# The ramp of a two-layer kernel in another order: conversions by halves, scan work later on TensorE, a cast on ScalarE, six dummy products

## The chip, the cores and the metric

The kernel runs on the 8 NeuronCores of one Trainium2 chip. Each core takes two of the sixteen graphs and shares nothing with the others. The metric is the time on the device in microseconds, that of the slowest core.

Each core has five engines, each with a queue of its own that it works through in order: TensorE (PE, matrix products), VectorE (DVE), ScalarE (ACT), GpSimd (POOL) and SyncE (SP, which here issues transfers). They meet only at semaphores: an instruction can wait until a counter has reached a value, and raises one when it is done.

## The reference, cut to what matters

`x` is (16, 512, 128), `adj` (16, 512, 512) of whole numbers 0 to 4. There are two residual layers.

```
# layer 1: a relational graph layer on the normalised x
masks = (adj[None] == [1, 2, 3, 4]).astype(f32)
h = einsum('rbnm,bmd->rbnd', masks, layernorm(x))
x = x + einsum('rbnd,rdo->bno', h, weight) + bias

# layer 2: thirty steps on the normalised x
def step(h):
    h = h + 0.01 * tanh(h)
    h = silu(h)
    h = layernorm(h) * ln_w + ln_b
    return h @ W.T + b
h = layernorm(x)
for _ in range(30): h = step(h)
x = x + h
```

Within a graph's rows, the thirty steps of layer 2 depend on one another; rows do not.

## The kernel before

**Tiling.** Each core has 2 graphs of 512 rows, 4 tiles of 128 rows each. Two tiles form a chunk, so there are 4 chunks (0 and 1 of the first graph, 2 and 3 of the second) of 128 partitions x 256 elements. An adjacency is loaded in halves of 128 x 512 whole numbers, two for each chunk.

**Layer 1, the ramp.** For each chunk: ScalarE turns the adjacency into bf16 (`convert`, L396); VectorE makes four masks from it (`compare`, L496, for chunks 0 and 1; `compare_all`, L503, for 2 and 3). VectorE normalises x (`normalise_x`, L476) and splits it into two f16 parts, high and low (`split_x`, L484 and L487). TensorE sums high and low part over the masks, relation by relation (`sum_masks`, L313, 8 products of 256 columns for a relation); ScalarE copies each sum out of PSUM (`copy_h`, L401); TensorE multiplies with the relation's weights (`times_weights`, L323; each f32 product is two records in the trace). VectorE adds the result and the bias to x (`add_x`, L517; `add_gnn_bias`, L510) and takes statistics; GpSimd raises the variance to the power -0.5 (`graph_rstd2`, L260); VectorE writes the start value of the scan (`normalise_h`, L527, called h0). The relations' sums share four PSUM banks, so a chunk's sums for a relation wait for the copy of the chunk before. Small work on the second layer's bias is done by `finish_w`, `split_bias` and `next_part`.

**Layer 2, the scan.** A step of a chunk is: tanh (ACT, L412), u (DVE, L602), silu of u (ACT, L417) for the statistics (DVE, L459), the variance (DVE, L621, or POOL, L269) and its power (POOL, L273); beside them the transpose of u (PE, `turn`, L336), silu of the transpose (ACT, L422), the product with the weights (PE, `product`, L345); then the result is scaled in PSUM (DVE, `scale`, L615) and a bias product is added (PE, `bias`, L354). The four chunks are interleaved.

**What sets the order.** All of it is written by hand. The ramp, with the first step of each chunk mixed in, is a list of calls on each engine. Then `run_scan` goes through a table `ORDER`, one round after another; a table `DONE` says how many steps of each stage a chunk has already done when the table takes over. A tuple in `DONE` holds one number for each chunk. The rounds' order is the same before and after the change; only `DONE` differs.

**Dummy products.** At the start TensorE runs `WARM_UP` = 12 products of ones over 512 columns into a PSUM bank that nobody reads (L330).

**Transfers.** SyncE issues, in this order: x of the first graph in two halves, adjacency of chunks 0 and 1 in four, x of the second graph, graph weights, constants, adjacency of chunks 2 and 3.

Of the kernel before, what the change touches and what calls it, by code (L numbers as in the profile page):

```python
# [5 lines left out]
ALU = mybir.AluOpType  # L6
ACT = mybir.ActivationFunctionType
# [11 lines left out]
SPLIT_SCALE = 4096.0  # L19
# [25 lines left out]
    "tanh": (2, 1, 1, 0), "u": (2, 1, 1, 0), "silu": (1, 1, 1, 0), "stats": (1, 1, 1, 0), "var": (1, 1, 1, 0),  # L45
    "rstd": (1, 1, 1, 0), "turn": (1, 1, 0, 0), "silu_T": (1, 1, 0, 0), "product": (1, 1, 0, 0),
    "scale": (1, 1, 0, 0), "bias": (1, 0, 0, 0),
# [8 lines left out]
def build(nc, x, adj_t, gnn_weight, columns, rows, out):  # L56
# [18 lines left out]
    with ExitStack() as ctx:  # L75
# [169 lines left out]
        def _(pool):  # L245
# [41 lines left out]
        def _(pe):  # L287
# [40 lines left out]
            pe.wait_ge(s_ones, 3)  # L328
            for _ in range(WARM_UP):
                nc.tensor.matmul(warm_ps, ones3[:, :], ones3[:, :].unsqueeze(1).broadcast_to([P, T, P]),  # L330
                                 start=True, stop=True)
# [24 lines left out]

            for half in range(HALVES):
                for r in range(R):
                    sum_masks(0, r, [half])
# [10 lines left out]
            step_turn(0, 0)  # L370
# [3 lines left out]
            step_product(0, 0)  # L374
            for r in range(1, R):
                sum_masks(3, r, range(HALVES))
            step_turn(1, 0)
            step_bias(0, 0)
            for r in range(R):
                times_weights(3, r)  # L380
            step_product(1, 0)
            run_scan("pe", {"turn": step_turn, "product": step_product, "bias": step_bias})

        @block.scalar
        def _(act):
# [5 lines left out]
            def convert(c):  # L391

                for half in range(HALVES):
                    own = slice(half * HT, (half + 1) * HT)
                    act.wait_ge(s_adj[c][half], 16)
                    nc.scalar.activation(adjT[:, c, own], adj_in[:, c, own], ACT.Identity).then_inc(s_conv[c], 1)  # L396
# [41 lines left out]
            step_tanh(1, 0)  # L438
            step_silu(1, 0)
            copy_h(3, 1)  # L440
# [3 lines left out]
            step_tanh(0, 1)  # L444
# [227 lines left out]
```

## Time and profile before

| | us |
|---|---|
| median of 3 runs | 172.02 |
| their range | 171.5 to 172.09 |
| the profiled execution | 172.37 |
| its span, slowest core (core 1) | 170.6 |
| span of the fastest core | 169.0 |
| VectorE busy, core 1 | 155.1 (91%) |
| TensorE busy | 145.9 (86%) |
| ScalarE busy | 132.3 (78%) |
| GpSimd busy | 104.1 (61%) |

The span goes from the first to the last instruction of a core; the time of the execution holds 1.8 us more. Times in the trace count from the span's start. The first adjacency lands near 6.7 us, the scan's table takes over near 35 us, and a round of the four chunks then takes about 4.4 us. "Busy" adds durations, and in a full queue an instruction starts a little before the one ahead of it ends. "[0.59 <-POOL rstd L260]" behind a row means that the engine stood idle 0.59 us before it, and what ended that.

### The profile page before, as it was taken

The numbers are of one execution on the slowest core, as the hardware profiler recorded it, in microseconds if no ns is written. First come the engines' busy times: TensorE is split into PE (matmuls) and PEld (weight loads), VectorE is DVE, ScalarE is ACT, GpSimd is POOL, SyncE is SP. The second block draws the span as 40 slices with busy tenths as digits, with TensorE's granted clock in tenths as the row PEclk, the third lists the DMA queues.
The fourth block names the chain that finished last, engine by engine and source line by source line (L and its number), as shares of the span: only waits on it lengthen the run. The fifth ranks groups of instructions, "written<-read, shape, count | busy, mean of one in ns | idle before, by whom it ended". The sixth has DMA issues, their size and how long they took to land.

```text
span 170.6 us, 3394 instructions; the slowest of 8 cores (169.0 to 170.6 us)
## 1 busy us (share of the span) xinstructions
PE 145.9 (86%) x1048; PEld 116.8 (68%) x1048; DVE 155.1 (91%) x507; ACT 132.3 (78%) x386; POOL 104.1 (61%) x193
## 2 busy tenths in 40 slices
PE   6799979869888888888888998888888889888881
PEld 2379869757776776777777777777677677777750
DVE  2799976878999999999999999999999999999992
ACT  3458332567899999999999999999999999999960
POOL 1202333445777777777777777777777777777751
PEclk9999999987999999999999999999999999999999
DMA  4991000000000000000000000000000000000002
GB/s 78 284 299 66 2 0 0 4 2 0 0 0 6 2 0 0 0 4 0 2 2 4 0 0 0 0 4 0 2 0 0 6 0 0 0 8 0 0 31 92
DMA packets 2708, 3.82 MB, mean 22 GB/s; under 512 B 385, under 2 KB 1538, under 8 KB 2690
## 3 DMA queue, kind: packets, MB, share of 16 engines
q1 hardware_dynamic: 2688, 3.61, 7.2%
q8 instruction: 8, 0.13, 0.3%
q14 instruction: 10, 0.08, 0.2%
q10 hardware_dynamic: 2, 0.00, 0.0%
HBM read 3.08 MB, written 0.52 MB: 21 GB/s over the span
## 4 chain that ended last, share of the span: by engine, by line
DVE 74%; PE 9%; issue 6%; POOL 3%; DMA 3%; ACT 2%; SPq 0%; POOLq 0%; DVEq 0%
DVE psum L615 28%; DVE stats L459 23%; DVE u L602 16%; PE psum L313 4%; DMA adj_in<-adj_t 3%; PE psum L323 2%; POOL rstd L260 2%; PE psum L345 2%; DVE var L621 1%; POOL rstd L273 1%; PE psum L336 1%; ACT tanh_out L412 1%; DVE h L527 1%; DVE x L510 1%; DVE masks L496 1%
## 5 line engine op out<-in xcount | busy, mean ns | idle before, releaser
L273 POOL TENSOR_TENSOR rstd<-var,minus_half 128x2 f32<-128x2 f32 x120 | 83.8, 698 | 40.3 <-DVE var L621 35.3
L345 PE MATMUL psum<-w,vT 128*128 128x128 f32 x480 | 78.0, 286 | 0.5 <-ACT vT L422 0.5
L345 PEld LDWEIGHTS psum<-w,vT 128*128 128x128 f32 x480 | 63.6, 193 | 5.5 <-ACT vT L422 1.4
L336 PE MATMUL psum<-consts,u 128*128 128x128 f32 x240 | 49.3, 289 | 17.3 <-DVE u L602 17.3
L615 DVE TENSOR_TENSOR psum<-psum,rstd 128x256 f32<-128x256 f32 x120 | 51.5, 429 | 1.1 <-POOL rstd L273 0.8
L459 DVE BATCH_NORM_STATS2 stats<-v 128x6 f32<-128x256 f32 x120 | 50.9, 424 | 1.3 <-ACT v L417 1.3
L422 ACT ACTIVATE vT<-psum 128x256 f32<-128x256 f32 x120 | 45.9, 383 | 7.6 <-PE psum L336 1.7
L417 ACT ACTIVATE v<-u 128x256 f32<-128x256 f32 x120 | 49.6, 413 | 2.5 <-DVE u L602 2.5
L412 ACT ACTIVATE tanh_out<-psum 128x256 f32<-128x256 f32 x116 | 44.2, 381 | 6.8 <-PE psum L354 6.0
L336 PEld LDWEIGHTS psum<-consts,u 128*128 128x128 f32 x240 | 27.5, 143 | 30.5 <-DVE u L602 30.0
L602 DVE SCALAR_TENSOR_TENSOR u<-tanh_out,psum 128x256 f32<-128x256 f32 x116 | 47.2, 407 | 0.3
L354 PE MATMUL psum<-bias,ones 128*128 128x256 bf16 x120 | 33.7, 281 | 1.5 <-DVE psum L615 1.5
L354 PEld LDWEIGHTS psum<-bias,ones 128*128 128x128 bf16 x120 | 11.8, 98 | 6.6 <-DVE psum L615 2.5
L269 POOL TENSOR_SCALAR var<-stats 128x2 f32<-128x2 f32 x60 | 13.0, 217 | 3.1 <-DVE stats L459 3.0
L313 PE MATMUL psum<-masks,x_hi 128*128 128x256 f16 x64 | 12.2, 273 | 1.3 <-DVE masks L496 1.3
L313 PE MATMUL psum<-masks,x_lo 128*128 128x256 f16 x64 | 12.2, 273 | 0.0
L621 DVE TENSOR_SCALAR var<-stats 128x2 f32<-128x2 f32 x60 | 10.2, 169 | 2.1
L260 POOL TENSOR_TENSOR rstd<-var,minus_half 128x2 f32<-128x2 f32 x4 | 4.6, 1160 | 8.6 <-DVE var L464 8.6
L401 ACT ACTIVATE hT<-psum 128x256 f32<-128x256 f32 x16 | 5.6, 380 | 5.1 <-PE psum L313 5.0
L254 POOL TENSOR_TENSOR rstd<-var,minus_half 128x2 f32<-128x2 f32 x4 | 2.7, 695 | 10.4 <-DVE var L464 10.4
L396 ACT ACTIVATE adjT<-adj_in 128x512 bf16<-128x512 int32 x8 | 5.0, 630 | 5.0 <-DMA adj_in<-adj_t 4.7
L313 PEld LDWEIGHTS psum<-masks,x_hi 128*128 128x128 f16 x64 | 6.0, 98 | 3.3 <-DVE masks L496 2.5
(41 smaller groups left out, 61.3 us busy)
## 6 DMA issues: line engine op xcount, KB each, us to landing
adj_in<-adj_t SPq DMA_DIRECT2D x8, 256.0 KB, 6.3
x<-x SPq DMA_DIRECT2D x4, 128.0 KB, 5.4
out<-x SPq DMA_DIRECT2D x4, 128.0 KB, 1.9
wg<-gnn_weight SPq DMA_DIRECT2D x1, 256.0 KB, 6.8
consts<-columns SPq DMA_DIRECT2D x1, 193.0 KB, 6.5
bias<-part SPq DMA_DIRECT2D x3, 0.2 KB, 1.6
ffn_bias<-rows ACTq DMA_DIRECT2D x1, 0.5 KB
```

Source lines behind the costliest of these rows:

```text
L269: nc.gpsimd.tensor_scalar(var[:, c], stats[:, c, :, 2], D * EPS, None, ALU.add).then_inc(s_var[c], 1)
L273: nc.gpsimd.tensor_tensor(rstd[:, c], var[:, c], minus_half[:, 0:TPC], ALU.pow)\
L313: last = nc.tensor.matmul(hT_ps[r], part_of_x[:, b, i, :], masks[:, c, r, i, :], start=(i == 0 and part_of_x is x_hi), stop=(i == T - 1 an ...
L336: last = nc.tensor.transpose(uT_ps[c][:, t, :], u[:, c, t, :], ident)
L345: last = nc.tensor.matmul(h_ps[c][:, t, :], vT[:, c, t, :], w2[:, :], start=(t == 0), stop=(t == TPC - 1))
L354: nc.tensor.matmul(h_ps[c], ones3[:, :], bias3[:, :].unsqueeze(1).broadcast_to([P, TPC, D]), start=False, stop=True, skip_group_check=True ...
L412: nc.scalar.activation(tanh_out[:, c], src, ACT.Tanh).then_inc(s_tanh[c], 1)
L417: nc.scalar.activation(v[:, c], u[:, c], ACT.Silu).then_inc(s_v[c], 1)
L422: nc.scalar.activation(vT[:, c], uT_ps[c], ACT.Silu).then_inc(s_vT[c], 1)
L459: return nc.vector.bn_stats(st.rearrange("p t s -> p (t s)"), src.rearrange("p t d -> p d t"))
L602: nc.vector.scalar_tensor_tensor(out=u[:, c], in0=tanh_out[:, c], scalar=TANH_SHARE, in1=h0[:, c] if step == 0 else h_ps[c], op0=ALU.mult, ...
L615: nc.vector.tensor_tensor(h_ps[c], h_ps[c], over_features(rstd[:, c]), ALU.mult)\
```

## The change

It touches the ramp's calls on four engines, and `DONE`. SyncE's order stays.

- ScalarE: `convert` takes one half at a time, and the conversions of chunks 2 and 3 stand between copies of h. The high part of the first graph's x is made here (`high_part`), from the same f32 values; VectorE makes only its low part.
- VectorE: `compare` can take some of the relations, and normalising the second half of x stands between the two pairs. `add_gnn_bias(0)` stands ahead of `finish_w`; the splitting of the bias is one block behind `add_x(0)`; the compares of chunk 3 stand behind `normalise_h(0)`; the first steps are in another order.
- TensorE: see the rows below. Six dummy products follow `step_product(1, 0)`.
- GpSimd: the second normalisation's powers stand earlier among the scan's first ones.
- `DONE` is lower for chunk 0's tanh and u and for chunk 1's silu_T and scale, and higher for chunk 2's turn.

```diff
-    "tanh": (2, 1, 1, 0), "u": (2, 1, 1, 0), "silu": (1, 1, 1, 0), ...
-    "rstd": (1, 1, 1, 0), "turn": (1, 1, 0, 0), "silu_T": (1, 1, 0, 0), "product": (1, 1, 0, 0),
-    "scale": (1, 1, 0, 0), "bias": (1, 0, 0, 0),
+    "tanh": (1, 1, 1, 0), "u": (1, 1, 1, 0), "silu": (1, 1, 1, 0), ...
+    "rstd": (1, 1, 1, 0), "turn": (1, 1, 1, 0), "silu_T": (1, 0, 0, 0), "product": (1, 1, 0, 0),
+    "scale": (1, 0, 0, 0), "bias": (1, 0, 0, 0),
...
 GpSimd
             graph_rstd2(0)
+            graph_rstd2(1)
             step_rstd(0, 0)
-            graph_rstd2(1)
             graph_rstd2(2)
             step_rstd(1, 0)
+            graph_rstd2(3)
             step_var(2, 0)
             step_rstd(2, 0)
-            graph_rstd2(3)
...
 TensorE
-            step_turn(0, 0)
             sum_masks(3, 0, range(HALVES))
             for r in range(R):
                 times_weights(2, r)
-            step_product(0, 0)
+            step_turn(0, 0)
             for r in range(1, R):
                 sum_masks(3, r, range(HALVES))
+            times_weights(3, 0)
+            times_weights(3, 1)
+            step_product(0, 0)
+            times_weights(3, 2)
+            times_weights(3, 3)
             step_turn(1, 0)
+            step_turn(2, 0)
             step_bias(0, 0)
-            for r in range(R):
-                times_weights(3, r)
             step_product(1, 0)
+            keep_clock(6)
...
 ScalarE
+            def high_part(half):
+                own = slice(half * HT, (half + 1) * HT)
+                act.wait_ge(s_xn, half + 1)
+                nc.scalar.activation(x_hi[:, 0, own], xn[:, 0, own], ACT.Identity,
+                                     scale=SPLIT_SCALE).then_inc(s_hi, 1)
-            convert(0)
-            convert(1)
+            high_part(0)
+            convert(0, 0)
+            convert(0, 1)
+            high_part(1)
+            convert(1, 0)
+            convert(1, 1)
             for r in range(R):
                 copy_h(0, r)
-            convert(2)
-            convert(3)
-            for r in range(R):
-                copy_h(1, r)
+            convert(2, 0)
+            copy_h(1, 0)
+            convert(2, 1)
+            copy_h(1, 1)
+            copy_h(1, 2)
+            convert(3, 0)
+            copy_h(1, 3)
+            convert(3, 1)
...
 VectorE
             normalise_x(0, 0)
             stats_of_x(0, 1)
             split_x(0, 0)
-            compare(0, 0)
+            compare(0, 0, [0, 1])
             normalise_x(0, 1)
+            compare(0, 0, [2, 3])
             split_x(0, 1)
             compare(0, 1)
...
+            add_gnn_bias(0)
             finish_w()
-            add_gnn_bias(0)
+            add_x(0)
             split_bias(0)
-            add_x(0)
             split_bias(1)
-            compare_all(3, [0])
             next_part(1)
...
             normalise_h(0)
-            add_gnn_bias(1)
+            compare_all(3, range(R))
```

In the rows below `hT` and `wg` are the copied sums and the graph weights, `consts<-u` is a turn, `w,vT` a product of the scan, `bias,ones` its bias product.

TensorE, from the graph weights' products of chunk 1 (y1) to the scan's table, before:

```order
L323 MATMUL psum<-wg,hT 128x128 x8
L336 MATMUL psum<-consts,u 128x128 x2
L313 MATMUL psum<-masks,x_hi 128x256 x2
...
L323 MATMUL psum<-wg,hT 128x128 x8
L345 MATMUL psum<-w,vT 128x128 x2
...
L336 MATMUL psum<-consts,u 128x128 x2
L354 MATMUL psum<-bias,ones 128x256
L323 MATMUL psum<-wg,hT 128x128 x8
L345 MATMUL psum<-w,vT 128x128 x2
L336 MATMUL psum<-consts,u 128x128 x4
```

The same place now:

```order
L323 MATMUL psum<-wg,hT 128x128 x8
L338 MATMUL psum<-consts,u 128x128 x2
L313 MATMUL psum<-masks,x_hi 128x256 x2
...
L323 MATMUL psum<-wg,hT 128x128 x4
L347 MATMUL psum<-w,vT 128x128 x2
L323 MATMUL psum<-wg,hT 128x128 x4
L338 MATMUL psum<-consts,u 128x128 x4
L356 MATMUL psum<-bias,ones 128x256
L347 MATMUL psum<-w,vT 128x128 x2
L331 MATMUL psum<-ones 128x512 x6
L338 MATMUL psum<-consts,u 128x128 x2
```

The first turn has moved behind y2, turn and bias product that stood ahead of the last graph product (y3) stand behind it, and six dummy products stand ahead of the table's first turn.

VectorE, at the end of the ramp, from the statistics ahead of h0(3), before (`h` is h0):

```order
L459 BN_STATS st<-x 128x6
L464 TENSOR_SCALAR var<-st 128x2
L615 TENSOR_TENSOR psum<-psum,rstd 128x256
L527 TENSOR_SCALAR h<-x,st,rstd 128x128 x2
L602 SCALAR_TENSOR_TENSOR u<-tanh_out,h 128x256
L459 BN_STATS stats<-v 128x6
L621 TENSOR_SCALAR var<-stats 128x2
```

And now:

```order
L479 BN_STATS st<-x 128x6
L484 TENSOR_SCALAR var<-st 128x2
L479 BN_STATS stats<-v 128x6
L548 TENSOR_SCALAR h<-x,st,rstd 128x128 x2
L619 SCALAR_TENSOR_TENSOR u<-tanh_out,psum 128x256
L632 TENSOR_TENSOR psum<-psum,rstd 128x256
L619 SCALAR_TENSOR_TENSOR u<-tanh_out,h 128x256
L479 BN_STATS stats<-v 128x6
L638 TENSOR_SCALAR var<-stats 128x2
```

Between h0(3) and the first u of chunk 3 (`u<-tanh_out,h`) there now stand chunk 0's u of step 1 and chunk 1's scale.

VectorE, behind x1's first addition (`add_x(0)`), before:

```order
L553 TENSOR_TENSOR rest<-bias,part 1x128
L503 TENSOR_SCALAR masks<-adjT 128x1024
L559 CAST part<-rest 1x128
L503 TENSOR_SCALAR masks<-adjT 128x1024
L553 TENSOR_TENSOR rest<-rest,part 1x128
L503 TENSOR_SCALAR masks<-adjT 128x1024
L559 CAST part<-rest 1x128
L503 TENSOR_SCALAR masks<-adjT 128x1024
L527 TENSOR_SCALAR h<-x,st,rstd 128x128 x2
```

And now:

```order
L570 CAST part<-bias 1x128
L574 TENSOR_TENSOR rest<-bias,part 1x128
L580 CAST part<-rest 1x128
L574 TENSOR_TENSOR rest<-rest,part 1x128
L580 CAST part<-rest 1x128
L548 TENSOR_SCALAR h<-x,st,rstd 128x128 x2
L524 TENSOR_SCALAR masks<-adjT 128x1024 x4
```

The four compares of chunk 3 have moved from ahead of h0(0) to behind it.

## Rows read from the trace of the kernel before

**Rows 1.** The page's chain that ended last, shares of the span by engine

```profile
DVE 74%; PE 9%; issue 6%; POOL 3%; DMA 3%; ACT 2%; SPq 0%; POOLq 0%; DVEq 0%
```

**Rows 2.** Spans and mean granted clock by core: two of the eight

```profile
core 1: 170.6 us, clock 0.989
core 4: 170.0 us, clock 0.991
```

**Rows 3.** Stretch 36.5 to 41, busy by engine, then PEclk: core 1, then core 4

```profile
36.50:41.00 4.50, 4.49 (x26) 3.85 (x25) 3.88 (x12) 2.90 (x10) 3.10 (x6) 0.62 0.01 2
36.50:41.00 4.50, 3.85 (x27) 3.10 (x28) 4.43 (x16) 3.99 (x13) 3.19 (x6) 1.00 0.01 2
```

**Rows 4.** Timeline of PE, core 1: start, us, line, records, idle before

```profile
9.82 0.39 PE L313 MATMUL psum<-masks,x_hi 128*128 128x256 f16 x2 [0.19 <-DVE masks L496]
...
20.99 1.95 PE L323 MATMUL psum<-wg,hT 128*128 128x128 f32 x16
...
24.06 0.44 PE L336 MATMUL psum<-consts,u 128*128 128x128 f32 x2 [1.12 <-DVE u L602]
...
25.21 1.95 PE L323 MATMUL psum<-wg,hT 128*128 128x128 f32 x16
26.99 0.61 PE L345 MATMUL psum<-w,vT 128*128 128x128 f32 x4
...
30.06 0.38 PE L336 MATMUL psum<-consts,u 128*128 128x128 f32 x2
...
30.39 2.12 PE L323 MATMUL psum<-wg,hT 128*128 128x128 f32 x16
...
36.20 0.44 PE L336 MATMUL psum<-consts,u 128*128 128x128 f32 x2 [1.27 <-DVE u L602]
```

**Rows 5.** Timeline of DVE, core 1, end of the ramp

```profile
32.75 0.41 DVE L517 TENSOR_TENSOR x<-psum,x 128x256 f32<-128x256 f32 x1
...
34.63 0.60 DVE L527 TENSOR_SCALAR h<-x,st,rstd 128x128 f32<-128x128 f32 x2 [0.46 <-POOL rstd L260]
35.72 0.42 DVE L602 SCALAR_TENSOR_TENSOR u<-tanh_out,h 128x256 f32<-128x256 f32 x1 [0.48 <-ACT tanh_out L412]
36.06 0.43 DVE L459 BATCH_NORM_STATS2 stats<-v 128x6 f32<-128x256 f32 x1
```

**Rows 6.** Timeline of DVE, var of the scan: core 1 twice, then core 4

```profile
36.52 0.17 DVE L621 TENSOR_SCALAR var<-stats 128x2 f32<-128x2 f32 x1
...
41.94 0.17 DVE L621 TENSOR_SCALAR var<-stats 128x2 f32<-128x2 f32 x1
...
36.88 0.17 DVE L621 TENSOR_SCALAR var<-stats 128x2 f32<-128x2 f32 x1
...
41.29 0.17 DVE L621 TENSOR_SCALAR var<-stats 128x2 f32<-128x2 f32 x1
```

**Rows 7.** Timeline of DVE, core 1, around the first masks

```profile
6.54 0.29 DVE L484 TENSOR_SCALAR x_hi<-xn 128x256 f16<-128x256 f32 x1
...
7.36 0.90 DVE L496 TENSOR_SCALAR masks<-adjT 128x512 f16<-128x512 bf16 x4
...
9.48 2.51 DVE L496 TENSOR_SCALAR masks<-adjT 128x512 f16<-128x512 bf16 x12
```

**Rows 8.** Timeline of ACT, core 1, then the page's group of silu

```profile
31.37 0.37 ACT L401 ACTIVATE hT<-psum 128x256 f32<-128x256 f32 x1
...
L417 ACT ACTIVATE v<-u 128x256 f32<-128x256 f32 x120 | 49.6, 413 | 2.5 <-DVE u L602 2.5
```

**Rows 9.** Timelines of POOL and DVE, core 1, the powers and the last compare

```profile
19.96 2.47 POOL L260 TENSOR_TENSOR rstd<-var,minus_half 128x2 f32<-128x2 f32 x1 [5.99 <-DVE var L464]
...
33.91 0.69 POOL L260 TENSOR_TENSOR rstd<-var,minus_half 128x2 f32<-128x2 f32 x1
...
21.47 0.41 DVE L503 TENSOR_SCALAR masks<-adjT 128x1024 f16<-128x1024 bf16 x1
```

**Rows 10.** Timeline of PE, core 1, the dummy products at the start

```profile
1.33 5.24 PE L330 MATMUL psum<-ones 128*128 128x512 bf16 x12 [1.33 <-DVE ones L455]
```

More of the change, by code:

```diff
@@ L44 @@
 DONE = {
-    "tanh": (2, 1, 1, 0), "u": (2, 1, 1, 0), "silu": (1, 1, 1, 0), "stats": (1, 1, 1, 0), "var": (1, 1, 1, 0),
-    "rstd": (1, 1, 1, 0), "turn": (1, 1, 0, 0), "silu_T": (1, 1, 0, 0), "product": (1, 1, 0, 0),
-    "scale": (1, 1, 0, 0), "bias": (1, 0, 0, 0),
+    "tanh": (1, 1, 1, 0), "u": (1, 1, 1, 0), "silu": (1, 1, 1, 0), "stats": (1, 1, 1, 0), "var": (1, 1, 1, 0),
+    "rstd": (1, 1, 1, 0), "turn": (1, 1, 1, 0), "silu_T": (1, 0, 0, 0), "product": (1, 1, 0, 0),
+    "scale": (1, 0, 0, 0), "bias": (1, 0, 0, 0),
 }
@@ L326, in times_weights, with keep_clock @@
                     last.then_inc(s_y, 1)
[L328 to L331, printed above, removed]
+            def keep_clock(count):
+                for _ in range(count):
+                    nc.tensor.matmul(warm_ps, ones3[:, :], ones3[:, :].unsqueeze(1).broadcast_to([P, T, P]),
+                                     start=True, stop=True)
             def step_turn(c, step):
@@ L355, in step_bias @@
                                  start=False, stop=True, skip_group_check=True).then_inc(s_h[c], 1)
+            pe.wait_ge(s_ones, 3)
+            keep_clock(WARM_UP)
             for half in range(HALVES):
@@ L389, in _, with convert @@
             nc.scalar.activation(warm[:, :], warm[:, :], ACT.Silu).then_inc(s_warm, 1)
[L391 to L396, printed above, removed]
+            def convert(c, half):
+                own = slice(half * HT, (half + 1) * HT)
+                act.wait_ge(s_adj[c][half], 16)
+                nc.scalar.activation(adjT[:, c, own], adj_in[:, c, own], ACT.Identity).then_inc(s_conv[c], 1)
+            def high_part(half):
+                own = slice(half * HT, (half + 1) * HT)
+                act.wait_ge(s_xn, half + 1)
+                nc.scalar.activation(x_hi[:, 0, own], xn[:, 0, own], ACT.Identity,
+                                     scale=SPLIT_SCALE).then_inc(s_hi, 1)
             def copy_h(c, r):
@@ L438, in _ @@
             step_tanh(1, 0)
+            copy_h(3, 1)
             step_silu(1, 0)
-            copy_h(3, 1)
             copy_h(3, 2)
@@ L482, in split_x @@
                 own = slice(half * HT, (half + 1) * HT)
-                dve.wait_ge(s_xn, b * HALVES + half + 1)
-                nc.vector.tensor_scalar(x_hi[:, b, own], xn[:, b, own], SPLIT_SCALE, None, ALU.mult)\
-                    .then_inc(s_hi, 1)
+                if b > 0:
+                    dve.wait_ge(s_xn, b * HALVES + half + 1)
+                    nc.vector.tensor_scalar(x_hi[:, b, own], xn[:, b, own], SPLIT_SCALE, None, ALU.mult)\
+                        .then_inc(s_hi, 1)
                 dve.wait_ge(s_hi, b * HALVES + half + 1)
@@ L489, in split_x, with compare @@
                     .then_inc(s_lo, 1)
-            def compare(c, half):
+            def compare(c, half, relations=range(R)):
                 dve.wait_ge(s_conv[c], half + 1)
                 own = slice(half * HT, (half + 1) * HT)
-                for r in range(R):
+                for r in relations:
                     nc.vector.tensor_scalar(masks[:, c, r, own], adjT[:, c, own], float(r + 1), None,
@@ L624, in _ @@
             step_u(0, 0)
+            add_x(1)
             step_stats(0, 0)
             step_var(0, 0)
-            add_x(1)
+            add_gnn_bias(1)
             normalise_h(1)
-            step_scale(0, 0)
             add_x(2)
             step_u(1, 0)
+            normalise_h(2)
             step_stats(1, 0)
             step_var(1, 0)
-            normalise_h(2)
             step_u(2, 0)
-            step_u(0, 1)
+            step_scale(0, 0)
+            add_x(3)
             step_stats(2, 0)
-            add_x(3)
-            step_scale(1, 0)
             normalise_h(3)
```

5 lines of the change are left out of this document (removed).

## The prediction, made before the changed kernel had run

> **What bounds the kernel now.** I read the chain of waits first: VectorE holds 74% of it [rows 1]. So the end is the time at which VectorE's queue gets full plus the work that is then left in it, and a change of the ramp is worth what it takes off the idle places and the work ahead of that point. Next the spans by core: the slowest is core 1, core 4 is 0.6 us behind it [rows 2]. Then the granted clock by core in the stretch 36.5 to 41: cores 0, 1 and 7 show 0.62, the other five 1.00 [rows 3]. Last the timelines of the ramp. "Chunk 3, step 0" is written (3,0).
>
> Two things set the point at which VectorE gets full. **One** is the chain of chunk 3. TensorE works almost without a break from 7.7 until the last product with the graph weights of chunk 3 (y3); from there add_x(3), statistics, GpSimd's power, h0(3) on VectorE, tanh and u(3,0). On core 1 y3 begins at 30.39 and ends at 32.51 [rows 4], h0(3) starts at 34.63, and before u(3,0) at 35.72 stands VectorE's last wait of the ramp [rows 5]. **The other** is the clock: TensorE stood idle 1.27 us before 36.20 [rows 4], then ran at half clock on three cores. What that costs is read between two var instructions two rounds apart: 36.52 to 41.94 on core 1, 5.42 us, and 36.88 to 41.29 on core 4, 4.41 us [rows 6]. So the low clock costs 1.0 us, and on core 4 it costs nothing. Beyond 42 us there is no wait on either.
>
> **The change, part by part.**
>
> *High part of the first x on ScalarE.* VectorE loses two casts of 0.29 us each, 0.33 with the wait for the result behind each [rows 7]. ScalarE takes them: no such row is in the trace. The nearest is silu of the same size from SBUF, 413 ns, and the copy of that size out of PSUM, 0.37 [rows 8]; I take 0.42, and 0.6 as the upper bound, which would cost 0.2 of the 0.28 found below. The first lies in ScalarE's wait for the adjacency, so it costs nothing; with the conversions late by that load anyway, VectorE's first compare still starts at 7.36 [rows 7]. The second stands behind two conversions and waits for xn of half 1, now behind two compares: 7.36 + 2 x 0.20 (12 compares took 2.51 [rows 7], 0.2 each in the queue) is 7.77, xn ends at 8.37, the high part at 8.82. Two compares cover most of that, the low part goes 8.86 to 9.20, then the compares of half 1 start, 0.28 earlier than the 9.48 of before. TensorE waited for exactly these at 9.82 [rows 4], so all its later work comes 0.28 earlier, as the rows show it queued from there to 20.99. Behind ScalarE's new wait stand the conversions of chunk 1: the first is done near 9.4 and wanted near 10.8.
>
> *Conversions by halves among the copies of h.* ScalarE's queue was idle before and after these blocks; a copy now waits for one conversion at most (four casts of 128x512 lie there, each longer than the 0.37 of a copy). The products with the weights of chunk 1 come 5 us later. Nothing.
>
> *TensorE's order.* Before: from turn(0,0) at 24.06 to the end of y3: turn and one relation of masks 1.15, y2 1.78, product(0,0) and three relations 3.07, turn(1,0) and bias(0,0) 0.33, y3 2.12; sum 8.45, that is 32.51 [rows 4]. Ahead of it y1 begins at 20.99 and takes 1.79 as y2 does, so TensorE could go on at 22.78; it waited for u(0,0) until 24.06. Now one relation of masks (0.88) and y2 (1.78) stand ahead of that turn, and turn(1,0) and bias(0,0) behind y3. So 22.78 - 0.28 = 22.50; plus 0.88, 1.78, turn 0.22, three relations 2.62, y3 and product(0,0) 1.78 + 0.45, last result 0.17: y3 ends at **30.40, 2.1 us earlier**. The 2.12 of before held a wait of 0.17 for the copy at 31.37 [rows 8]; that copy still stands behind tanh(2,0), for which I get 29.0, so the copy ends near 29.6 and is wanted at 29.9.
>
> *VectorE's order.* compare_all(3) now stands behind h0(0), and h0(0) behind GpSimd's power: a new wait, with the masks of chunk 3 queued behind it and TensorE behind them from 22.5. On core 1 that power took 2.47 us, 19.96 to 22.43, while VectorE ran the four compares, the last until 21.88; later ones took 0.69 [rows 9]. Now it starts near 19.1 beside five small operations of the bias. If it still takes 2.47, h0(0) starts at 21.6 and the first mask is there at 22.6: 0.15 too late. If it takes 0.69, nothing is late. I take a cost of 0.1. The split operations of the bias, which now wait for one another, lie in the same wait of VectorE for that power and cost nothing.
>
> On this the Trainium skill (page "SBUF — State Buffer", practical consequences) says that VectorE and GpSimd share a pair of ports under an exclusive lock, which VectorE's fast-mode casts and comparisons take, and that the loser is blocked whole. The row of 2.47 agrees. By that rule the power is short in the new order and the step costs 0 in place of 0.15. The same section lets an operation with two SBUF inputs block a reading GpSimd, which speaks against the second bias addition near 25.3, beside the power of (0,0); its result is wanted at 29.7 only.
>
> *From y3 to a full queue.* Before, add_x(3) began 0.24 after y3, since VectorE was busy, and h0(3) 1.88 after it. Now VectorE waits there: 30.43 + 1.88 = 32.31. h0(3) takes 0.52 of queue. Behind it now stand u(0,1) and scale(1,0), together 0.65 (0.34 is what an operation of 0.42 takes in the queue [rows 5]); they cover the tanh of chunk 3, for which VectorE had lost 35.72 - 34.63 - 0.52 = 0.57. u(3,0) starts at 33.48, 2.24 earlier, and from there both orders hold the same work.
>
> *Six dummy products*, behind product(1,0), ahead of turn(0,1). Twelve like them took 5.24 at the start [rows 10], 0.42 each, which is the 1.2 GHz level; at 2.4 GHz 0.21 each, 1.3 in all. TensorE is through with product(1,0) near 31.6 and u(0,1) comes near 33.4, so they lie in a hole of 1.8 and cost nothing. They leave TensorE with no idle place as long as the 1.27 ahead of the fall. I take it that the clock stays up.
>
> *GpSimd's order*: the moved entries each wait for later results. Nothing.
>
> **Sum.** The ramp gives 2.24, less 0.1 for the first power, near 2.1; bounds 1.7 (power and copy both late) and 2.4. The clock gives 1.0 on core 1, nothing on core 4. Core 1: 170.6 - 1.0 - 2.1 = 167.5; core 4: 170.0 - 2.1 = 167.9, now the slowest. The profiled execution was 172.37 with a span of 170.6, so 1.8 lies around it: 169.7. The median of the runs is 0.35 lower, 169.3 on its scale. I say **169.5**, since small waits on second semaphores are not in the walk.
>
> **Rivals.**
> 1. *The clock still falls*, on the slowest core, in or after the hole that the dummies fill. For it: the fall came on three cores of eight, so its moment is chance. Against: the idle place is nearly closed. Price 1.0 as in [rows 6], and dummies at 0.42 each need 2.5 where 1.8 is free, 0.7 more at most: 170.5 to 171.2, say 170.8.
> 2. *ScalarE's queue holds y3.* The last copy of chunk 3 stands behind tanh(2,0), that behind h0(2) and a power. In the trace this cost 0.17; my slack is 0.3. If h0(2) is 1 us late it costs 0.7: 170.2.
> 3. *The ramp's gain is given back*: VectorE meets scale(1,0), scale(2,0) and the turns behind the dummies unready and waits there instead. The change then does only the clock's part; core 4 stays at 170.0, the time at 171.5. Against: I find each operand ready by 0.2 us or more.
> 4. *Slower: the rounds don't close.* Entering the scan with chunk 0 further back could leave one hole in each round where the trace has none. At 2.5 us of gain over 28 rounds it decides from 0.09 us a round; at 0.15 the time is 169.5 + 4.2 = 173.7. Against: after the low clock on core 1, three holes closed within one round.
>
> **How the numbers follow.** Forecast 0.64 (168.8 to 170.0), rival 1 0.12, rival 2 0.12, rival 3 0.08, rival 4 0.04. To leave out two in ten I take 168.7 to 170.9. Half a per cent of 172.02, about what a measurement here can tell from no change, is 0.86 us: faster is below 171.16. That holds the forecast, rivals 1 and 2: 0.88. Rival 3 is the same, 0.08; rival 4 slower, 0.04.
>
> **What would show it.** y3 ending near 30.4 on core 1 with its adjacency as late as here; the first power of the second normalisation under 1 us; h0(3) near 32.3 and no wait on VectorE behind it; a granted clock of 1.00 on all cores up to 160; dummies 0.21 apart; VectorE's waits for h0 shorter in sum. Wrong is the forecast if TensorE has a wait of over 0.3 between 10 and 30, if a clock of 0.5 stands anywhere in 28 to 45, or if VectorE idles beyond 36.

## The result and the profile after

| | before | after |
|---|---|---|
| median, us | 171.93 | 169.41 |
| lowest to highest of 4 runs | 171.5 to 172.09 | 169.2 to 172.48 |
| ratio after/before, 95% interval | | 0.9854 [0.9833, 0.9874] |

The change takes 1.5% off, 2.5 us. The forecast was 169.5. The ratios, and the counts of cores below, leave out the executions that are over 1.5% above the fastest of their kernel or have one die slower than the other; the medians hold all of them.

The execution that was profiled took 172.48 because one core, core 0, was late: its first adjacency landed 2 to 3 us later than on the others. So I read the steps on cores 1 and 4, on which the prediction was worked out. The spans:

```profile
core 0: 170.7 us, clock 0.988
core 1: 167.3 us, clock 0.997
core 4: 167.1 us, clock 0.996
```

The other five lie between 166.7 and 167.5. Against [rows 2], core 1 lost 3.3 us and core 4 2.9. Of core 1's 3.3, 0.45 is not the change's: its adjacency came that much earlier in this execution. The granted clock in 40 slices, and the page's chain of waits (both of core 0):

```profile
PEclk9969999999999999999999999999999999999999
DVE 71%; PE 14%; issue 6%; DMA 4%; POOL 1%; SPq 0%; POOLq 0%; ACT 0%; DVEq 0%
```

VectorE still holds the chain. Beside it stand TensorE and, on this core, the late load (DMA 4%); ScalarE is gone from it and GpSimd nearly so. The one low slice is the late start of core 0. The windows 33 to 37, 37 to 41 and 41 to 45 show a granted clock of 1.00 on all eight cores; here are two of them on core 1 (columns: window, length, TensorE busy, instructions, granted clock, DMA share, GB/s). [Rows 3] showed 0.62 on core 1.

```profile
core 1: us, PE busy (x), PEclk, DMA share, GB/s
33.00:37.00 4.00, 3.80 (x28) 1.00 0.01 2
37.00:41.00 4.00, 3.46 (x27) 1.00 0.00 0
```

**TensorE**, timeline of core 1 (start, duration, engine, line, operation, count, idle time before). Behind the first row it has no wait until 33.02; y3 is now two groups of eight, and the dummies run 0.22 apart:

```profile
7.26 0.39 PE L313 MATMUL psum<-masks,x_hi 128*128 128x256 f16 x2 [0.89 <-DVE masks L517]
...
27.63 1.06 PE L323 MATMUL psum<-wg,hT 128*128 128x128 f32 x8
28.53 0.61 PE L347 MATMUL psum<-w,vT 128*128 128x128 f32 x4
28.97 1.06 PE L323 MATMUL psum<-wg,hT 128*128 128x128 f32 x8
...
31.27 1.46 PE L331 MATMUL psum<-ones 128*128 128x512 bf16 x6
33.02 0.44 PE L338 MATMUL psum<-consts,u 128*128 128x128 f32 x2 [0.29 <-DVE u L619]
```

y3 ends at 28.97 + 1.06 = 30.03, before at 32.51 [rows 4]. The adjacency came earlier here (first product 7.26, before 7.71), so compare from that product: 22.77 us to the end of y3 now, 24.80 before. The gain to there is 2.03. The idle 1.27 ahead of turn(0,1) [rows 4] is 0.29.

**VectorE**, same core:

```profile
30.14 0.42 DVE L538 TENSOR_TENSOR x<-psum,x 128x256 f32<-128x256 f32 x1 [0.53 <-PE psum L323]
...
32.03 0.60 DVE L548 TENSOR_SCALAR h<-x,st,rstd 128x128 f32<-128x128 f32 x2 [0.47 <-POOL rstd L260]
32.55 0.42 DVE L619 SCALAR_TENSOR_TENSOR u<-tanh_out,psum 128x256 f32<-128x256 f32 x1
32.88 0.43 DVE L632 TENSOR_TENSOR psum<-psum,rstd 128x256 f32<-128x256 f32 x1
33.22 0.42 DVE L619 SCALAR_TENSOR_TENSOR u<-tanh_out,h 128x256 f32<-128x256 f32 x1
```

h0(3) starts 1.89 after add_x(3) and is VectorE's last wait of the ramp; u(3,0) at 33.22 has none, where [rows 5] had 0.48. No wait stands behind it until 160. Over the eight cores the median start of u(3,0) went from 35.40 to 33.22 (here without the late core 0), and from u(3,0) on VectorE needs 128.3 to 128.5 us to its first wait for the last power of the scan in both kernels, 129.4 on the three cores of before whose clock fell. So a ramp is compared by its u(3,0).

**GpSimd**, core 4: the first power of the second normalisation, 2.47 before [rows 9], and the end of the ramp, where chunk 3's power (L260) stands ahead of (2,0)'s variance and power:

```profile
18.84 0.69 POOL L260 TENSOR_TENSOR rstd<-var,minus_half 128x2 f32<-128x2 f32 x1 [5.46 <-DVE var L484]
...
31.36 0.69 POOL L260 TENSOR_TENSOR rstd<-var,minus_half 128x2 f32<-128x2 f32 x1 [2.04 <-DVE var L484]
32.02 0.22 POOL L269 TENSOR_SCALAR var<-stats 128x2 f32<-128x2 f32 x1
32.32 0.71 POOL L273 TENSOR_TENSOR rstd<-var,minus_half 128x2 f32<-128x2 f32 x1
```

**Core 4 gained more than the steps of core 1.** Its u(3,0) went from 36.08 to 33.27, 2.81 us, with no fall of the clock in it; the rows of before and after:

```profile
36.08 0.43 DVE L602 SCALAR_TENSOR_TENSOR u<-tanh_out,h 128x256 f32<-128x256 f32 x1 [0.48 <-ACT tanh_out L412]
33.27 0.41 DVE L619 SCALAR_TENSOR_TENSOR u<-tanh_out,h 128x256 f32<-128x256 f32 x1
```

Before, its TensorE stood here:

```profile
17.15 0.46 PE L292 MATMUL psum<-wT_scaled,centre 128*128 128x128 f32 x2 [0.85 <-ACT hT L401]
```

and ScalarE's timeline of before on that core names the reason: the copies of chunk 1's h stood behind all four conversions of chunks 2 and 3, which waited for their adjacency:

```profile
13.30 2.62 ACT L396 ACTIVATE adjT<-adj_in 128x512 bf16<-128x512 int32 x4 [1.86 <-DMA adj_in<-adj_t]
15.82 1.19 ACT L401 ACTIVATE hT<-psum 128x256 f32<-128x256 f32 x4
```

After, the conversions alternate with the copies, and TensorE has no wait there:

```profile
12.83 0.63 ACT L403 ACTIVATE adjT<-adj_in 128x512 bf16<-128x512 int32 x1 [1.26 <-DMA adj_in<-adj_t]
13.36 0.37 ACT L415 ACTIVATE hT<-psum 128x256 f32<-128x256 f32 x1
13.63 0.62 ACT L403 ACTIVATE adjT<-adj_in 128x512 bf16<-128x512 int32 x1
```

This wait was there before on seven of eight cores (0.24 on core 0, 0.38, 0.47, 0.85, 0.30, 0.67 and 0.35 on cores 2 to 7). Core 1, on which I walked the ramp, was the one without it. After, only core 6 shows it, with 0.29. The other profiled executions agree: with the old conversions (before, runs 2 and 11) a wait of 0.16 or more stands here on 21 of 24 cores, with the new ones (after and the other ten runs) on 7 of 88.

On core 4 the second half's masks came at 9.22, 0.12 later than the 9.10 of before. The forecast gain of 2.24 minus the 0.28 of that step, minus 0.12, plus 0.85 is 2.69; measured 2.81. Most of the rest is the measure of the wait: in a full queue the next product starts 1.79 behind the start of y0 (14.35), here it started 2.80 behind it, so the delay was 1.01 and the sum is 2.85.

### The profile page after: what moved, and what is told of

It reads as the page before. It is cut to its first block, busy times and chain, and to the rows that moved or that the text cites. A ratio compares the mean times of both kernels' runs of the same rounds, so it can differ in the third digit from the quotient of the medians.

```text
span 170.7 us, 3406 instructions; the slowest of 8 cores (166.7 to 170.7 us)
## 1 busy us (share of the span) xinstructions
PE 146.6 (86%) x1054; PEld 116.8 (68%) x1054; DVE 154.2 (90%) x505; ACT 133.0 (78%) x388; POOL 103.0 (60%) x193
## 4 chain that ended last, share of the span: by engine, by line
DVE 71%; PE 14%; issue 6%; DMA 4%; POOL 1%; SPq 0%; POOLq 0%; ACT 0%; DVEq 0%
DVE psum L632 29%; DVE stats L479 23%; DVE u L619 16%; PE psum L313 9%; PE psum L323 4%; DMA adj_in<-adj_t 4%; DVE var L638 1%; POOL rstd L273 1%; SPq L215 0%; POOLq L75 0%; POOL rstd L260 0%; ACT adjT L403 0%; PE psum L347 0%; DVE st L479 0%; POOL var L269 0%
## 5 line engine op out<-in xcount | busy, mean ns | idle before, releaser
L273 POOL TENSOR_TENSOR rstd<-var,minus_half 128x2 f32<-128x2 f32 x120 | 84.2, 702 | 36.7 <-DVE var L638 31.7
L347 PE MATMUL psum<-w,vT 128*128 128x128 f32 x480 | 77.0, 283 | 0.1
L347 PEld LDWEIGHTS psum<-w,vT 128*128 128x128 f32 x480 | 62.8, 191 | 5.0 <-ACT vT L436 0.6
L356 PE MATMUL psum<-bias,ones 128*128 128x256 bf16 x120 | 33.3, 278 | 1.5 <-DVE psum L632 1.5
L313 PE MATMUL psum<-masks,x_hi 128*128 128x256 f16 x64 | 13.3, 291 | 2.9 <-DVE masks L517 2.9
L313 PE MATMUL psum<-masks,x_lo 128*128 128x256 f16 x64 | 13.2, 291 | 0.0
L260 POOL TENSOR_TENSOR rstd<-var,minus_half 128x2 f32<-128x2 f32 x4 | 3.0, 752 | 14.2 <-DVE var L484 14.2
L415 ACT ACTIVATE hT<-psum 128x256 f32<-128x256 f32 x16 | 6.1, 382 | 6.4 <-PE psum L313 6.3
L254 POOL TENSOR_TENSOR rstd<-var,minus_half 128x2 f32<-128x2 f32 x4 | 2.9, 732 | 11.6 <-DVE var L484 11.6
L313 PEld LDWEIGHTS psum<-masks,x_hi 128*128 128x128 f16 x64 | 6.5, 104 | 4.9 <-DVE masks L517 3.6
L323 PE MATMUL psum<-wg,hT 128*128 128x128 f32 x64 | 8.0, 275 | 0.0
```

Of the source, the lines that this page charges most:

```text
L273: nc.gpsimd.tensor_tensor(rstd[:, c], var[:, c], minus_half[:, 0:TPC], ALU.pow)\
L313: last = nc.tensor.matmul(hT_ps[r], part_of_x[:, b, i, :], masks[:, c, r, i, :], start=(i == 0 and part_of_x is x_hi), stop=(i == T - 1 an ...
L323: last = nc.tensor.matmul(y_ps[c][:, t, :], hT[:, c, r, t * P:(t + 1) * P], wg[:, r, :], start=(r == 0 and t == 0), stop=(r == R - 1 and t ...
L347: last = nc.tensor.matmul(h_ps[c][:, t, :], vT[:, c, t, :], w2[:, :], start=(t == 0), stop=(t == TPC - 1))
L356: nc.tensor.matmul(h_ps[c], ones3[:, :], bias3[:, :].unsqueeze(1).broadcast_to([P, TPC, D]), start=False, stop=True, skip_group_check=True ...
```

## The experiments

My theory after the result: VectorE fills up 2 to 2.5 us earlier because y3 comes earlier and stands behind no wait; the dummies keep the clock; the other moves only give the waiting engines work. The rivals: one part does all of it, or the clock alone does. Diffs are against the kernel after unless said. "Median core" is the median span over all cores and executions of a kernel, undisturbed by a late load on one core: 169.5 before, 167.2 after. The runs were made in three sessions on different chips, each with the kernel before (171.82 to 172.39) but without the kernel after, so a few tenths between 169.41 and a run's median are not shown by the medians alone.

| kernel | median us | ratio to before [95%] | median core |
|---|---|---|---|
| 1 without the dummies | 170.24 | 0.9863 [0.9803, 0.9923] | 167.1 |
| 3 compares ahead of h0(0) | 169.12 | 0.981 [0.9754, 0.9867] | 167.0 |
| 4 turn(0,0) early | 169.35 | 0.9836 [0.9778, 0.9894] | 167.1 |
| 5 both of these | 169.91 | 0.9878 [0.9834, 0.9923] | 167.6 |
| 6 y3 behind product, turn, bias | 170.5 | 0.9917 [0.9875, 0.9959] | 168.2 |
| 2 before, with dummies | 172.09 | 0.999 [0.9962, 1.0018] | 169.5 |
| 7 second high part on VectorE | 169.93 | 0.9853 [0.982, 0.9886] | 167.5 |
| 8 y3 ahead of product(0,0) | 169.3 | 0.9821 [0.9792, 0.985] | 167.0 |
| 9 compares beside the power | 169.32 | 0.9856 [0.9836, 0.9876] | 167.0 |
| 10 VectorE's tail as before | 170.76 | 0.9937 [0.9924, 0.9951] | 168.6 |
| 11 before, with the new tail | 174.13 | 1.0145 [1.0111, 1.018] | 171.5 |
| 12 compares first, y3 first | 169.24 | 0.9849 [0.9833, 0.9865] | 167.0 |

**1. Without the dummies.**

```diff
-            keep_clock(6)
```

> The changed kernel without the six dummy products. My theory (the dummies keep the clock up): TensorE then stands idle some 1.7 us ahead of the table's first turn, more than the 1.27 us of the kernel before, so the granted clock falls to half on most cores near 35 to 38 us and VectorE gets holes worth about 1.0 us: 170.3 to 170.5 against 169.4. Rival (the dummies are idle filling, the gain is the ramp's alone): no fall, or one that costs nothing, 169.4.

The median core is as fast as with them, so the dummies cost nothing. The slowest core is not: two cores of the profiled execution show half clock from 33.4 on, the other six 1.00. Windows 33 to 37 of core 3, and its TensorE at the start of it:

```profile
33.00:37.00 4.00, 4.00 (x22) 0.57 0.01 2
```

```profile
32.95 0.44 PE L338 MATMUL psum<-consts,u 128*128 128x128 f32 x2 [1.59 <-DVE u L618]
33.22 0.91 PE L347 MATMUL psum<-w,vT 128*128 128x128 f32 x4
```

The products go from 0.61 to 0.91 and then 1.06, and VectorE gets waits of 0.41, 0.20 and 0.18 behind them. The time is up 0.8 us. The intervals of the two ratios overlap, but the clocks leave little doubt: 10 of 40 cores have a mean clock of 0.986 or less here (their spans are 167.5 to 168.8), against 1 of 232 in the kernel after and runs 3, 4, 8, 9 and 12, which keep the dummies, and that one had a late first load and ended at 169.1.

**2. The same dummies in the kernel before**, behind its product(1,0) (diff against before).

```diff
             step_product(1, 0)
+            for _ in range(6):
+                nc.tensor.matmul(warm_ps, ones3[:, :], ones3[:, :].unsqueeze(1).broadcast_to([P, T, P]),
+                                 start=True, stop=True)
```

> The kernel before with the six dummy products behind product(1,0), nothing else. If the low clock is worth 1.0 us on the cores that show it and the slowest core is one of them in most runs, the time falls to the next core without it, 0.3 to 0.6 us: 171.3 to 171.6 against 171.9. Rival: there is no room in TensorE's queue (it idles 1.27 us, the dummies need 1.3), so they delay the turn of chunk 3 and the time is 172 or more.

No core of the profiled execution falls to half clock (before: three; over all executions of this run 3 of 96 cores have a mean clock of 0.983 or less), yet the time is the same within the interval. So the clock alone does not make the change. One reason is that its fall is rare: in the three sessions only 15 of 312 cores of the kernel before show the 0.989 of the fallen cores (another 5, at 0.979 to 0.981, fit a late first load), and the 23 of 39 executions without any such core have a median of 171.71 where all have 171.85. The clock is worth about 0.1 us in the median. Rival 3 of the prediction falls by the rows of VectorE above: u(3,0) is 2.2 earlier and no wait gives it back.

**3. The compares of chunk 3 ahead of h0(0)**, behind the splitting of the bias.

```diff
-            normalise_h(0)
             compare_all(3, range(R))
+            normalise_h(0)
```

> The changed kernel with the four compares of chunk 3 ahead of h0(0) again, as one block. If the fast compares block GpSimd's power, it takes about 2.3 us again in place of 0.69 and h0(0) comes 1.3 to 1.9 us later. Theory of the prediction: TensorE has work until the turn of (0,0) and nothing later moves: 169.4 to 169.6. Rival (this move is where the ramp's gain comes from): 170.5 or more.

**4. turn(0,0) where it was**, ahead of the first masks of chunk 3.

```diff
+            step_turn(0, 0)
             sum_masks(3, 0, range(HALVES))
             for r in range(R):
                 times_weights(2, r)
-            step_turn(0, 0)
```

> The changed kernel with turn(0,0) ahead of the first masks of chunk 3 on TensorE again. The prediction put most of the gain (1.3 of 2.1 us) on moving this turn: by that 170.5. Rival: u(0,0) is now ready at 22.2 us, as VectorE makes h0(0) before the compares, so the turn no longer waits there: 169.4 to 169.5. Then turn and compares each do the work that the other does.

**5. Both**, the two diffs above together.

> The changed kernel with both undone: compares of chunk 3 ahead of h0(0), and turn(0,0) ahead of chunk 3's first masks. If each of the two alone covers for the other, this one costs more than the sum of the two single ones: TensorE waits about 0.6 to 1.0 us for u(0,0), 170.0 to 170.4. Rival: costs as the single ones do, 169.5.

Neither alone costs anything: with the compares early, u(0,0) comes 0.6 later, but TensorE has a relation of masks and y2 ahead of its turn; with the turn early, u(0,0) is there in time (turn at 21.58 on core 1, without a wait). Together TensorE stands again, timeline of core 0:

```profile
23.01 0.44 PE L338 MATMUL psum<-consts,u 128*128 128x128 f32 x2 [0.48 <-DVE u L619]
```

and 0.4 to 0.5 us is lost (time and median core). Each covers for the other. From the start of y1 to the turn it is 2.43 here, 3.07 before [rows 4], 1.79 without a wait: so half of the old delay of 1.28 comes back. The other half stays away, since u(0,0) is earlier also because the power ahead of it takes 0.69 in place of 2.47 and add_x(0) stands earlier; no run separates these two.

**6. y3 behind product(0,0), turn(1,0) and bias(0,0)**, turn(2,0) behind it.

```diff
-            times_weights(3, 0)
-            times_weights(3, 1)
             step_product(0, 0)
-            times_weights(3, 2)
-            times_weights(3, 3)
             step_turn(1, 0)
-            step_turn(2, 0)
             step_bias(0, 0)
+            for r in range(R):
+                times_weights(3, r)
+            step_turn(2, 0)
             step_product(1, 0)
```

> The changed kernel with product(0,0), turn(1,0) and bias(0,0) all ahead of the last graph products (y3). Own cost 0.33 us, plus TensorE's wait for scale(0,0) ahead of that bias, about 0.5: y3 ends 0.8 to 0.9 later, 170.2 to 170.3. Rival (VectorE's other work hides it): 169.4.

Timeline of TensorE, core 0, and what VectorE then waits:

```profile
28.72 0.28 PE L356 MATMUL psum<-bias,ones 128*128 128x256 bf16 x1 [0.67 <-DVE psum L630]
28.84 1.95 PE L323 MATMUL psum<-wg,hT 128*128 128x128 f32 x16
```

```profile
30.89 0.42 DVE L536 TENSOR_TENSOR x<-psum,x 128x256 f32<-128x256 f32 x1 [2.23 <-PE psum L323]
```

1.0 us on the median core. The two small steps take 0.33, but the bias also waits 0.67 for scale(0,0), which VectorE now has later.

**7. The high part of the second half on VectorE.**

```diff
-            high_part(1)
...
-                if b > 0:
+                if b > 0 or half > 0:
```

> The changed kernel with the high part of the second half of x back on VectorE, the first one left on ScalarE. In the trace of the changed kernel on core 4 that high part stood on ScalarE behind a conversion that waited for its load, and TensorE waited 0.74 us for it. If that sits on the path: 168.9 to 169.3. The prediction had the move worth 0.28 us on a core whose load comes late: 169.6 to 169.7.

The time is up 0.5 us and the median core 0.3, and this is not the price of the edit. u(3,0) comes no later (median of the cores 33.0, after 33.2). From there VectorE stands twice in the middle of the scan, on all eight cores of the profiled execution, and for nothing that the profile shows:

```profile
85.12 0.43 DVE L631 TENSOR_TENSOR psum<-psum,rstd 128x256 f32<-128x256 f32 x1 [0.26 <-issue]
148.08 0.43 DVE L631 TENSOR_TENSOR psum<-psum,rstd 128x256 f32<-128x256 f32 x1 [0.25 <-issue]
```

None of the other profiled executions has these places, and without their 0.51 the median core would be at 167.0, as fast as the kernel after (an estimate). What causes them is open.

The high part itself shows in the distance from TensorE's first product to the first one of the second half. With the old order it is 2.10 or 2.11 on 23 of 24 cores (2.24 on core 4 of before), 1.98 or 1.99 in this run on seven of eight. With the high part on ScalarE it is 1.83 at best, as on core 1, but it ranges up to 3.35 and is above 2.12 on 28 of 76 cores: there high_part(1) stands on ScalarE behind a conversion whose load is late, as on core 4 above. The median of the 76 is 1.99. So the compares between the halves bring 0.12. Moving the second high part brings 0.16 more where the load is early; where it is late it costs some 0.7 beside the lateness itself (on core 3 of the kernel after the conversion, all that the masks need, ends at 8.59, and they start at 9.26). On the median it brings nothing.

**8. y3 whole, ahead of product(0,0)**, and add_x(3) ahead of scale(0,0).

```diff
-            step_product(0, 0)
             times_weights(3, 2)
             times_weights(3, 3)
+            step_product(0, 0)
...
-            step_scale(0, 0)
             add_x(3)
+            step_scale(0, 0)
```

> The changed kernel with all four graph products of chunk 3 ahead of product(0,0) on TensorE and add_x(3) ahead of scale(0,0) on VectorE. By the prediction's own step (the end of y3 sets the end) y3 ends 0.45 us earlier; h0(3) then leaves less to cover behind it: 169.1 to 169.3. Rival (another engine is late next, product(0,0) to scale to tanh of chunk 0): 169.4 to 169.6.

On core 1 h0(3) starts at 31.74 without a wait, 11.24 behind the start of y1 where it was 11.68, so 0.44 earlier. But bias(0,0) now waits 0.72 for scale(0,0), product(1,0) behind it comes later, and VectorE gets a wait (the same on all eight cores):

```profile
34.12 0.43 DVE L632 TENSOR_TENSOR psum<-psum,rstd 128x256 f32<-128x256 f32 x1 [0.23 <-PE psum L347]
```

About 0.2 is left, as the median core has it (167.0 against 167.2); the time can't tell it from the kernel after. The same together with the diff of 3 (run 12):

> The changed kernel with two edits together: the compares of chunk 3 as a block ahead of h0(0), and all graph products of chunk 3 ahead of product(0,0), add_x(3) ahead of scale(0,0). Alone they gave 169.12 and 169.30, against 169.4. If y3 0.45 us earlier counts: 168.9 to 169.1. Rival: the scatter of the loads hides it, 169.2 to 169.4.

169.24, with the same wait of 0.23: no measurable gain over run 8. Whether an order without this wait would keep the whole 0.44 was not tried.

**9. The compares right behind add_x(0)**, beside GpSimd's first power.

```diff
             add_x(0)
+            compare_all(3, range(R))
             split_bias(0)
...
             normalise_h(0)
-            compare_all(3, range(R))
```

> The changed kernel with the four compares of chunk 3 right behind add_x(0), ahead of the splitting of the bias, so that they run just while GpSimd computes the first power of the second normalisation. In the changed kernel and in the run with the compares behind the splitting that power took 0.69 us. If VectorE's fast compares shut GpSimd out: it takes 1.7 to 2.0 us, ending about 0.55 after the last compare, and every other power is as before. Rival (the 2.47 us of the kernel before had another cause, such as the small operations of the bias): 0.69. The time is 169.1 to 169.5 either way, since h0(0) waits for the splitting too.

GpSimd and VectorE of core 5:

```profile
18.78 0.96 POOL L260 TENSOR_TENSOR rstd<-var,minus_half 128x2 f32<-128x2 f32 x1 [5.46 <-DVE var L484]
```

```profile
18.61 1.43 DVE L524 TENSOR_SCALAR masks<-adjT 128x1024 f16<-128x1024 bf16 x4
```

0.95 or 0.96 on all eight cores. The four compares (18.61 to 20.04) cover this power from its start to its end and lengthen it by 0.27, not by the 1.78 of before. So "the compares block GpSimd" does not by itself explain the 2.47, which stands on all eight cores of before and again on all eight of run 11 (2.46 on one). What differs in the kernel before is that the four compares alternate with small casts and subtractions of the bias [rows 9]; whether that alternation makes the 2.47 was not tried and stays open.

**10. VectorE's tail as before**: u(0,1) ahead of add_x(3), scale(1,0) ahead of h0(3), tanh(0,1) early on ScalarE.

```diff
-            add_x(3)
+            step_u(0, 1)
             step_stats(2, 0)
+            add_x(3)
+            step_scale(1, 0)
             normalise_h(3)
```

> The changed kernel with VectorE's end of the ramp as before: u(0,1) ahead of the statistics of (2,0) and of add_x(3), scale(1,0) ahead of h0(3), tanh(0,1) before the scan's table on ScalarE. TensorE's order stays the changed one. Theory (the two orders belong together): u(0,1) now needs bias(0,0), which stands behind y3, so add_x(3) starts 1.3 us later, and the tanh of chunk 3 is uncovered: 1.3 to 1.6 us slower, 170.7 to 171.0, a little more where the clock falls. Rival (only TensorE's order matters): 169.4.

Timeline of VectorE, core 5:

```profile
30.88 0.42 DVE L620 SCALAR_TENSOR_TENSOR u<-tanh_out,psum 128x256 f32<-128x256 f32 x1 [1.42 <-ACT tanh_out L426]
...
33.45 0.60 DVE L549 TENSOR_SCALAR h<-x,st,rstd 128x128 f32<-128x128 f32 x2 [0.46 <-POOL rstd L260]
...
34.53 0.42 DVE L620 SCALAR_TENSOR_TENSOR u<-tanh_out,h 128x256 f32<-128x256 f32 x1 [0.48 <-ACT tanh_out L426]
```

1.4 us on the median core: add_x(3) stands behind a u that isn't ready, and the tanh of chunk 3 has no work of VectorE beside it. VectorE's new order is needed for y3's gain to arrive.

**11. The kernel before with the new tail** of TensorE, VectorE and ScalarE, GpSimd's order as it was, no dummies (diff against before; of it, VectorE's part).

```diff
-            step_u(0, 1)
-            step_stats(2, 0)
+            step_scale(0, 0)
             add_x(3)
-            step_scale(1, 0)
+            step_stats(2, 0)
             normalise_h(3)
```

> The kernel before with the end of the ramp alone from the change: product(0,0) in the middle of y3, turn(1,0) and bias(0,0) behind it on TensorE, and VectorE's and the tables' order to match; compares, conversions, first turn, high part and GpSimd as before, no dummies. Adding up the waits by the rows of before, scale(0,0) and the rest now hang on copies that stand behind tanh(2,0), and nothing is won: 172.0 to 172.9, the walk says 0.7 slower. Rival (each part brings its own share, this one 1 us as undoing it cost): 171.0.

Slower than before by 2.3 us. On core 3 y3 ends at 32.11, 11.02 behind the start of y1 where it was 11.52 [rows 4], so 0.5 earlier. But on GpSimd and then VectorE:

```profile
33.73 0.22 POOL L269 TENSOR_SCALAR var<-stats 128x2 f32<-128x2 f32 x1 [2.85 <-DVE stats L459]
34.03 0.71 POOL L273 TENSOR_TENSOR rstd<-var,minus_half 128x2 f32<-128x2 f32 x1
34.70 0.69 POOL L260 TENSOR_TENSOR rstd<-var,minus_half 128x2 f32<-128x2 f32 x1
```

```profile
35.43 0.60 DVE L527 TENSOR_SCALAR h<-x,st,rstd 128x128 f32<-128x128 f32 x2 [1.79 <-POOL rstd L260]
```

Chunk 3's power stands in GpSimd's queue behind the variance and power of (2,0), whose statistics VectorE now makes after add_x(3). Its operand was ready at 33.3; it starts at 34.70. VectorE waits 1.79 in place of 0.46, and TensorE then 2.69 ahead of turn(0,1); five of eight cores ran at a lower clock in 36 to 42 (0.50 to 0.77), and over all executions 37 of 48 cores have a mean clock of 0.989 or less. From y1 to u(3,0) it is 15.52 on core 3, before 14.73: the ramp is 0.8 longer, and the rest of the loss is the clock. By these rows the ramp would be 0.5 shorter than before without the 1.33 that GpSimd's order adds (an estimate; no run has this tail with the new order of GpSimd and nothing else).

## Why the prediction came out as it did

The total and its sign were right, by 0.1 us. In part that is luck: the forecast was the time of core 4, for which I had 167.9, and core 4 came to 167.1; the cores that were slowest in the undisturbed executions lie at 167.4 to 167.6. Step by step:

- **y3 2.1 earlier: right in size.** Forecast 22.69 us from the first product to the end of y3, measured 22.77 [rows 4]. **Its causes were mis-sized.** I put 1.3 on the move of turn(0,0); put back alone it costs nothing, and with the compares early as well 0.64 of the old delay comes back, 0.4 to 0.5 in time. What frees it is u(0,0) coming earlier or the work ahead of the turn, and one of the two is enough. turn(1,0) and bias(0,0) behind y3 I put at 0.33; the block costs 1.0, since the bias would also wait 0.67 for scale(0,0).
- **From y3 to a full queue: right.** 1.89 from add_x(3) to h0(3) (forecast 1.88), 1.19 from there to u(3,0) (forecast 1.17), no wait behind it. u(3,0) is 25.96 after the first product, forecast 33.48 - 7.71 = 25.77, so the ramp of core 1 gained 2.05 where I had 2.24 less 0.1.
- **The clock and the dummies: right.** 1.00 on all cores in 33 to 45; six dummies in 1.46 us, which cost nothing (run 1). Forecast 1.0 for a fall; of core 1's 3.3, 3.3 - 0.45 - 2.05 = 0.8 is left for it, and leaving the dummies out costs 0.8 in the median. But the fall that I read on three cores of eight is rare in the kernel before (15 of 312 cores), so in the medians it is worth about 0.1 (run 2). The forecast took no harm, since it went by core 4, which had no fall.
- **The high part: right on core 1 alone.** 0.40 to 0.42 on ScalarE, 0.28 earlier on core 1, as forecast. On core 4 the second adjacency half was late, ScalarE's high part stood behind its conversion, and TensorE waited 0.74 where it had waited 0.32. I had written that the second one "stands behind two conversions" and had not asked how late the second can be; run 7 shows that on the median core nothing is gained by moving it.
- **"Conversions by halves ... Nothing": failed.** It was read on core 1 alone, the one core of eight where the copies behind the conversions held nobody. On the others the block of four held TensorE for 0.24 to 0.85. So core 4, for which I had 167.9 as the slowest, came to 167.1. No run put the conversions back alone. The rows name the cause, 21 of 24 cores with the old order and 7 of 88 with the new one have the wait, and it accounts for core 4's ramp to within 0.04 to 0.12.
- **"GpSimd's order ... Nothing": failed.** In run 11 the old order there cost 1.3 us of waiting at h0(3) and, with the clock, more than the tail gained. By these rows it is a condition of the gain. I had asked whether the moved entries wait for later results, and not what stands behind an entry that comes late: here (2,0)'s statistics, which VectorE's reordering had made late. In the kernel after it alone was not put back.
- **The first power at a cost of 0.1: right to within that** (0.69, no wait of TensorE). The reason was not confirmed: run 9 shows four compares in a row costing the power 0.27. The Trainium skill (page "SBUF — State Buffer", practical consequences) has the shared ports locked for a whole instruction. 0.27 lies within one compare of 0.36 (1.43 / 4), so run 9 is compatible with that; the 1.78 more of before is longer than all four compares in a row (1.43), so a wait for compares alone does not explain it. Two other powers of core 4, at 24.28 beside a bias addition and at 26.28 beside a u, took 0.96 and 0.94: an overlap costs GpSimd 0.1 to 0.3 us in these traces.
- **Rivals.** The clock did not fall; the copies of chunk 3's h were early (the last ends at 28.6 on core 4, wanted near 29.5); the gain was not given back; the rounds closed. That the core first at the full queue is not the one that was first before shows in the spans: all but the late core lie within 0.8 us.

The two failed steps lie on opposite sides: one was a gain I had not counted, the other a danger the change had already met. The right total therefore does not confirm each term: the high part and the clock were each worth less across cores and executions than on the one core that I read.

## What to carry to other kernels

Walk a ramp on every core before writing "nothing" beside a step: a wait that depends on when a transfer lands can be missing on just the core that one reads. When one engine's order is changed, take each other engine's queue and ask of every entry whether something wanted sooner now stands behind it; reorderings of several engines are one change, and one half of this one, alone, was slower than none. A few dummy products in a hole are a cheap guard for the clock where they end before the next real operand comes, but show their worth on the slowest core, not on the median one. And before a few tenths of a microsecond are read as the price of an edit, see in the trace where they arise: run 7 lost its time at 85 and 148 us, far behind the place that was edited.

## What the runs showed of the hardware

- **A late first adjacency costs more than its lateness.** On core 0 of the profiled execution the first real product had an idle time of 2.89 ahead of it, and the products then ran at half clock until 13.0:

```profile
9.35 0.44 PE L313 MATMUL psum<-masks,x_hi 128*128 128x256 f16 x2 [2.89 <-DVE masks L517]
9.58 0.63 PE L313 MATMUL psum<-masks,x_lo 128*128 128x256 f16 x2
...
12.99 0.38 PE L313 MATMUL psum<-masks,x_lo 128*128 128x256 f16 x2
```

  It ended at 170.7 against 167.1 to 167.5 of cores 1, 3, 4 and 6: more than the 2.1 by which its first product was later than core 1's.
- **The clock's fall is not the same on all cores.** In the profiled execution of run 1 seven of the eight cores show the hole of 1.58 or 1.59 us ahead of turn(0,1), and two fell; before, three of eight (cores 0, 1 and 7) behind 1.27 or 1.28. Counted by a core's mean clock (0.989 or less), the share grows with the hole: 1 of 232 where it is at most 0.3 us, 15 of 312 at 1.27, 10 of 40 at 1.58, 37 of 48 at 2.69 (run 11).
- **GpSimd's small power beside VectorE** took 0.69 alone, 0.95 to 0.96 beside compares or a bias addition, 0.79 to 0.94 beside a u, and 2.47 in one place whose cause stays open.
- **An engine can stand without a wait on record.** In run 7 VectorE, in a full queue, lost 0.26 and 0.25 us at two places 63 us apart, the same on all eight cores, and in no other profiled execution.
